# One row of 32 attention steps over two layers, with routing and experts spread between its units

## The edit

The two rows of 16 steps become one row of 32 steps (160 units), and `scores_q` and `max_turn` look ahead over the layers' border. Within a unit `scores_q` now stands ahead of `scores_k`. The product with values is cut into four pieces (one for each key tile), one behind each of the first four units; the copy of the product follows in the fifth unit and the normalisation one step later. Routing of a batch, its layer-0 experts, and its layer-1 input stages are spread over the units that follow its last step of layer 0: routing over 10 units, 17 expert stages over 17, the input over 10, and the next unit holds the first layer-1 `scores_q` of that batch. The experts' hidden tiles leave the buffer of the weights and share memory with `slots`. Layer 1's `load_operands` of batch 2 is issued ahead of the expert weights. Counters that assumed the old order are taken from two tables, `NORM` and `RESIDUAL`; where a hunk only swaps such an index it is left out.

```diff
--- before.py
+++ after.py
@@ -53,6 +53,10 @@
 
 COUPLES = (((0, 0, 0),), ((0, 1, 0), (0, 3, 384)), ((1, 0, 0),), ((1, 1, 0), (1, 3, 384)),
            ((0, 2, 0), (1, 2, 256)))
+
+
+WHERE = {(2 * pr + v, j): (2 * k + v, c0) for k, jobs in enumerate(COUPLES) for pr, j, c0 in jobs for v in range(2)}
+READY = [max(WHERE[h, j][0] for h in range(GH)) + 1 for j in range(NI)]
 
 
 
@@ -160,7 +164,9 @@
 
         kflat = kop[:].rearrange("p a h t -> p a (h t)")
         qflat = qop[:].rearrange("p a h t -> p a (h t)")
-        slots = [sb(f"slots{k}", [P, NI, NE, CAPACITY], BF16) for k in range(2)]
+        shared = [sb(f"shared{k}", [P, NI * NE * CAPACITY // 2]) for k in range(2)]
+        slots = [t[:].bitcast(BF16).rearrange("p (i e n) -> p i e n", i=NI, e=NE) for t in shared]
+        hid0 = [t[:, 0:FC[0] * T].rearrange("p (f n) -> p f n", f=FC[0]) for t in shared]
         slotsT = [kflat[0:CAPACITY, 0,:], kflat[0:CAPACITY, 1,:], qflat[0:CAPACITY, 0,:], qflat[0:CAPACITY, 1,:]]
         slotsT = [t.rearrange("p (e t) -> p e t", e=NE) for t in slotsT]
         bufT = pw[:, 0:5,:].rearrange("p a n -> p (a n)").rearrange("p (e b n) -> p e b n", e=NE, b=B)
@@ -299,18 +305,18 @@
                     sp.dma_start(w2_0.rearrange("p e k n -> p (e k) n"),
                                  a["L0_ffn_W2"].rearrange("e (k p) n -> p (e k) n", p=P)).then_inc(ld_moe, 16)
                 write_parts(L, 2)
+                load_operands(L, 2)
                 if L == 1:
                     sp.wait_ge(acc_step, B * NE * NI)
                     for e in range(W_SLOTS):
                         load_expert(e)
-                load_operands(L, 2)
                 write_parts(L, 3)
                 load_operands(L, 3)
             for e in range(W_SLOTS, NE):
                 load_expert(e)
             ov = out.rearrange("b (i p) c -> b p i c", p=P)
             for b in range(B):
-                sp.wait_ge(x_done, (2 * LAYERS - 1) * B + b + 1)
+                sp.wait_ge(x_done, RESIDUAL[1, 1, b] + 1)
                 sp.dma_start(ov[b], x[:, b * NI:(b + 1) * NI,:]).then_inc(stored, 16)
             sp.wait_ge(stored, 16 * B)
 
...
@@ -487,7 +493,7 @@
                 b, e = divmod(n, NE)
                 for f in range(FC[0]):
                     src = next_bank()
-                    nc.scalar.activation(pw[:, (n % 3) * FC[0] + f,:], src[:], ACT.Relu,
+                    nc.scalar.activation(hid0[n % 2][:, f,:], src[:], ACT.Relu,
                                          bias=b1[0][:, e, f:f + 1]).then_inc(hidden0, 1)
 
             def dispatch(b, k):
...
@@ -704,27 +710,23 @@
                             if half == 1 and nth == len(jobs) - 1:
                                 last.then_inc(bank_full, 1)
 
-            def weigh(L, s):
+            def weigh(L, s, j):
 
                 b, g = divmod(s, NG)
                 gs = L * STEPS + s
-                if g == 0:
-                    pe.wait_ge(v_ready, NI * (L * B + b + 1))
-                if gs >= 1:
-                    pe.wait_ge(pv_copied, gs)
-                pe.wait_ge(weights, ST_UNITS * (gs + 1))
-                where = {}
-                for k2, jobs in enumerate(COUPLES):
-                    for pr, j, c0 in jobs:
-                        for v in range(2):
-                            where[2 * pr + v, j] = ((s % 2) * ST_UNITS + 2 * k2 + v, c0)
-                for j in range(NI):
-                    for h in range(GH):
-                        slot, c0 = where[h, j]
-                        col = (g * GH + h) * VW
-                        last = mm(pvb[32 * h:32 * h + 32, j * P:T], vaug[:, b * NI + j, col:col + 32],
-                                  pw[:, slot, c0:c0 + T - j * P], start=(j == 0), stop=(j == NI - 1))
-                last.then_inc(pv_done, 1)
+                if j == 0:
+                    if g == 0:
+                        pe.wait_ge(v_ready, NI * (L * B + b + 1))
+                    if gs >= 1:
+                        pe.wait_ge(pv_copied, gs)
+                pe.wait_ge(weights, ST_UNITS * gs + READY[j])
+                for h in range(GH):
+                    slot, c0 = WHERE[h, j]
+                    col = (g * GH + h) * VW
+                    last = mm(pvb[32 * h:32 * h + 32, j * P:T], vaug[:, b * NI + j, col:col + 32],
+                              pw[:, (s % 2) * ST_UNITS + slot, c0:c0 + T - j * P], start=(j == 0), stop=(j == NI - 1))
+                if j == NI - 1:
+                    last.then_inc(pv_done, 1)
 
             def normalise(L, s):
                 gs = L * STEPS + s
...
@@ -959,12 +961,13 @@
 
 
             def stat(L, half, b):
-                n = (2 * L + half) * B + b
-                if n < B:
+                n = NORM[L, half, b]
+                if L == half == 0:
                     v.wait_ge(ld_x[b], 16)
                 else:
-                    v.wait_ge(x_done, n - B + 1)
-                    v.wait_ge(ln_xn, NI * (n - B + 1))
+                    before_it = (L, 0, b) if half else (L - 1, 1, b)
+                    v.wait_ge(x_done, RESIDUAL[before_it] + 1)
+                    v.wait_ge(ln_xn, NI * (NORM[before_it] + 1))
                 for i in range(NI):
                     V.bn_stats(stats[:, b, i,:], x[:, b * NI + i,:]).then_inc(ln_stat, 1)
                 for i in range(NI):
...
@@ -1345,28 +1348,30 @@
 
 
 def routing_stages(L, b):
-    out = norm_stages(L, 1, b) + [("logits", L, b), ("route_exp", L, b), ("route", L, b), ("gates", L, b)]
-    return out + ([("gate_turn", b), ("acc_start", b)] if L == 0 else [("position", b)])
+    out = norm_stages(L, 1, b) + [SPACE, ("logits", L, b), SPACE, ("route_exp", L, b), SPACE, ("route", L, b),
+                                  ("gates", L, b), SPACE, SPACE]
+    return out + ([("gate_turn", b), SPACE, ("acc_start", b)] if L == 0 else [("position", b)])
 
 
 LEAD = 3
-
-
-def attention_step(L, s, extras):
-    base = []
-    for u in range(len(COUPLES)):
-        base.append(("scores_k", L, s, u))
-        if s + LEAD < STEPS:
-            base.append(("scores_q", L, s + LEAD, u))
-        if u == 2 and s + LEAD - 1 < STEPS:
-            base.append(("max_turn", L, s + LEAD - 1))
-        if s and u == 1:
-            base.append(("weigh", L, s - 1))
-        if s and u == 2:
-            base.append(("weigh_copy", L, s - 1))
-        if s and u == 3:
-            base.append(("normalise", L, s - 1))
-    return with_extras(base, extras)
+UNITS = len(COUPLES)
+
+
+def attention_unit(gs, u):
+
+    out, (L, s) = [], divmod(gs, STEPS)
+    if gs + LEAD < LAYERS * STEPS:
+        out.append(("scores_q", *divmod(gs + LEAD, STEPS), u))
+    out.append(("scores_k", L, s, u))
+    if u == 2 and gs + LEAD - 1 < LAYERS * STEPS:
+        out.append(("max_turn", *divmod(gs + LEAD - 1, STEPS)))
+    if gs and u < NI:
+        out.append(("weigh", *divmod(gs - 1, STEPS), u))
+    if gs > 1 and u == 1:
+        out.append(("normalise", *divmod(gs - 2, STEPS)))
+    if gs and u == 4:
+        out.append(("weigh_copy", *divmod(gs - 1, STEPS)))
+    return out
 
 
 def first_scores(L):
@@ -1378,25 +1383,20 @@
     return out
 
 
-def attention_stages(L, more):
-
+def experts_of(b):
     out = []
-    pending = []
-    for s in range(STEPS):
-        extras = list(more.get(s, []))
-        b, r = divmod(s, NG)
-        if b:
-            done = routing_stages(L, b - 1)
-            extras = {0: [], 1: [("out_turn", L, b - 1), ("project", L, b - 1)] + done[:2], 2: done[2:7],
-                      3: done[7:]}[r] + extras
-        out += attention_step(L, s, extras)
+    for n in range(b * NE, (b + 1) * NE):
+        if n == b * NE:
+            out.append(("hidden", n))
+        out += ([("hidden", n + 1)] if n + 1 < (b + 1) * NE else []) + [("outputs", n)]
     return out
 
 
-def tail_stages(L):
-
-    return ([("weigh", L, STEPS - 1), ("weigh_copy", L, STEPS - 1)],
-            [("normalise", L, STEPS - 1), ("out_turn", L, B - 1), ("project", L, B - 1)] + routing_stages(L, B - 1))
+def spread(more, first, end, stages):
+
+    n = end - first
+    for k in range(n):
+        more.setdefault(first + k, []).extend(stages[len(stages) * k // n:len(stages) * (k + 1) // n])
 
 
 def order():
@@ -1406,44 +1406,36 @@
     one, two = input_stages(0, 0), input_stages(0, 1)
     out += one[:6] + [("widen",)] + one[6:9] + n[1][1:3] + one[9:] + n[1][3:] + two[:3]
     out += [("modulation", 1)] + with_extras(first_scores(0), two[3:] + [stage for both in zip(n[2], n[3]) for stage in both if stage != SPACE])
-    factors = [[("gate_factors", L, half) for half in range(2)] for L in range(LAYERS)]
-    two, three = input_stages(0, 2), input_stages(0, 3)
-    out += attention_stages(0, {0: two[:5], 1: two[5:10], 2: two[10:], 3: factors[0], 4: three[:5], 5: three[5:10],
-                                6: three[10:], 7: factors[1] + [("low_rank",)]})
-
-    now, tail = tail_stages(0)
-    out += now
-    groups = []
-    for b in range(B):
-        for e in range(NE):
```

(58 more changed lines are left out.)

## The program it belongs to

```python
x = L0_attn_x
# sa, ca, ga, sb, cb, gb: shifts, scales and gates of layer 0, from silu(L0_c) @ L0_wmod
h = _layernorm(x) * (1 + ca) + sa
x = x + ga * _L0_attn_ref(h, ...)     # scores = q k^T / sqrt(8), causal softmax, times v, @ W_o
h = _layernorm(x) * (1 + cb) + sb
x = x + gb * _L0_ffn_ref(h, ...)
    # gate = softmax of the top 2 of h @ Wr + br
    # h1 = relu(h @ W1[e] + b1[e]);  y[e] = h1 @ W2[e] + b2[e];  out = sum_e gate[:, e] * y[e]
# the same for layer 1, with its own weights
h = _layernorm(x) * (1 + ca) + sa
x = x + ga * _L1_attn_ref(h, ...)     # low-rank weights added, 16 heads, causal softmax
h = _layernorm(x) * (1 + cb) + sb
x = x + gb * _L1_ffn_ref(h, ...)      # top 2 of 8 experts, capacity int(512 / 8 * 1.25) = 80
```

## Baseline

| what | value |
|---|---|
| time, median of 3 runs (lowest to highest) | 708.42 us (708.16 to 714.69) |
| profiled execution: its own time / its span | 708.34 us / 706.6 us |
| mean granted TensorE clock | 0.875 |
| TensorE busy | 594.5 us (84%) |
| VectorE busy | 450.8 us (64%) |
| ScalarE busy | 322.7 us (46%) |
| GpSimd busy | 97.5 us (14%) |
| products with values (L725), first to last start | 82.3 to 593.0 us |
| of this, the 1024 matmuls' busy time | 96.3 us |
| Exp of the scores (L452) x320, busy | 173.3 us |

### Profiler output for the unedited kernel

How to read it: one execution, slowest core, us unless ns; L and a number is a source line. 1 busy time by engine, 2 the same in 40 slices (tenths; PEclk the granted TensorE clock), 3 DMA queues, 4 the chain that set the end, 5 groups by cost and what they waited for, 6 DMA issues and landing times.

```text
span 706.6 us, 15723 instructions
## 1 busy us (share of the span) xinstructions
PE 594.5 (84%) x6356; PEld 389.0 (55%) x6356; DVE 450.8 (64%) x1213; ACT 322.7 (46%) x594; POOL 97.5 (14%) x161
## 2 busy tenths in 40 slices
PE   4776887879888789999998868898888878989995
PEld 2544445446544447677665634565454534767884
DVE  4779866877896424445567687878778463461436
ACT  1212545544654753354433355665645553445330
POOL 5003211211121200000101131212120110000000
PEclk9655879987988999999999977999997867789999
DMA  7454622113100000003322161141100000001212
GB/s 199 122 169 125 165 58 80 48 48 91 32 5 3 4 1 1 1 7 85 114 76 85 39 175 38 42 136 44 34 5 3 3 3 1 1 1 32 60 31 60
DMA packets 43279, 39.34 MB, mean 56 GB/s; under 512 B 5692, under 2 KB 40892, under 8 KB 43196
## 3 DMA queue, kind: packets, MB, share of 16 engines
q1 hardware_dynamic: 40136, 37.54, 18.9%
q0 software_dynamic: 3072, 0.80, 0.6%
HBM read 24.03 MB, written 14.22 MB: 54 GB/s over the span
## 4 chain that ended last, share of the span: by engine, by line
PE 65%; DVE 18%; ACT 8%; issue 6%; DMA 2%; POOL 1%; DVEq 0%; ACTq 0%
PE pvb L725 13%; PE pair L808 8%; PE bank L799 8%; PE bank L696 6%; ACT pw L452 4%; PE pair L667 3%; PE bank L854 3%; PE pair L879 2%; DVE negmax L1066 2%; PE bank L820 2%; PE bank L847 2%; DVE negmax L1064 2%; PE bank L702 2%; PE pair L609 2%; DVE negmax L1060 2%
## 5 line engine op out<-in xcount | busy, mean ns | idle before, releaser
L452 ACT ACTIVATE pw<-bank 128x512 f32<-128x512 f32 x320 | 173.3, 594 | 133.7 <-PE bank L702 132.1
L696 PE MATMUL bank<-qop,kop 55*128 55x384 bf16 (+3 forms) x512 | 76.7, 329 | 37.5 <-ACT pw L452 35.6
L667 PE MATMUL pair<-kop,qop 55*128 55x384 bf16 (+3 forms) x512 | 79.1, 337 | 26.6 <-DVE negmax L1068 12.0
L725 PE MATMUL pvb<-pw,vaug 128*32 128x512 f32 (+3 forms) x1024 | 96.3, 526 | 1.4 <-ACT pw L452 1.4
L1064 DVE TENSOR_REDUCE negmax<-pair 128x2 f32<-128x1024 f32 x64 | 78.0, 1218 | 29.8 <-PE pair L673 29.8
L1215 DVE SCALAR_TENSOR_TENSOR xn<-pair,gate,xn 128x128 f32<-128x128 f32 x128 | 36.0, 343 | 62.9 <-PE pair L808 62.9
L490 ACT ACTIVATE pw<-bank,rest 128x512 f32<-128x512 f32 x64 | 43.6, 686 | 62.6 <-PE bank L799 62.3
L808 PEld LDWEIGHTS pair<-w,pw 128*128 128x128 f32 x512 | 62.1, 192 | 15.6 <-issue 13.4
L1066 DVE TENSOR_REDUCE negmax<-pair 128x2 f32<-128x768 f32 x64 | 60.9, 951 | 12.5 <-PE pair L673 12.3
L725 PEld LDWEIGHTS pvb<-pw,vaug 128*32 128x32 f32 x1024 | 34.3, 126 | 57.1 <-issue 50.6
L808 PE MATMUL pair<-w,pw 128*128 128x128 f32 x512 | 62.4, 275 | 0.7 <-DVE negmax L1068 0.7
(11 more groups left out here) (177 smaller groups left out, 855.6 us busy)
## 6 DMA issues: line engine op xcount, KB each, us to landing
qop<-scr_q SPq DMA_DIRECT2D x64, 102.0 KB
scr_q<-parts SPq DMA_DIRECT2D x48, 128.0 KB, 2.4
scr_k<-parts SPq DMA_DIRECT2D x48, 128.0 KB, 2.4
kop<-scr_k SPq DMA_DIRECT2D x64, 96.0 KB
w<-in_L_ffn_W SPq DMA_DIRECT2D x16, 256.0 KB, 3.3
x<-in_L_attn_x SPq DMA_DIRECT2D x4, 256.0 KB, 8.4
qop<-scr_m POOLq DMA_DIRECT2D x64, 6.0 KB, 1.9
w<-in_L_ffn_W SPq DMA_DIRECT2D x1, 1024.0 KB, 9.9
```

The source lines that it names most:

```text
L452: nc.scalar.activation(pw[:, (s % 2) * ST_UNITS + 2 * k + v,:], src[:], ACT.Exp, scale=SCALE)\
L667: mm(u[:, v, c0:c0 + n], qop[rows, b % 2, 2 * g + pr, i * P:(i + 1) * P], kop[rows, b % 2, 2 * g + pr, 0:n], start=True, stop=False)
L696: mm(dst[v][:, c0:c0 + n], kop[rows, b % 2, 2 * g + pr, j * P:(j + 1) * P], qop[rows, b % 2, 2 * g + pr, j * P:T], start=True, stop=False)
L725: last = mm(pvb[32 * h:32 * h + 32, j * P:T], vaug[:, b * NI + j, col:col + 32], pw[:, slot, c0:c0 + T - j * P], start=(j == 0), stop=(j = ...
```

## A guess before measuring

TensorE was taken to bound the kernel, unevenly, idling in attention on Exp and row maxima. Terms of -20, -10, -10 and +20 us, with 5 us more from the layers' border, gave 25 us less: 684 us, range 658 to 712.

## Timing with the edit

The edit cost 0.64% of the run time.

The kernel after takes 713.39 us (median of 20 runs), the kernel before 708.44 us; the ratio is 1.0064 with a 95% interval of 1.0034 to 1.0095. It is slower by 0.6%. Ratios here compare only the runs in the faster of two states, so they can differ by up to 1% from the quotient of two medians. The profiled execution of the kernel after has a span of 709.9 us at a mean granted clock of 0.888, where the kernel before had 706.6 us at 0.875.

A forecast was written before the change was run, and what follows sets the result against it.

The forecast's parts named there:

- product with values in four pieces: In 18 attention steps without expert stages, the cut product and `scores_q` ahead of `scores_k` give Exp time: about -10 us.
- merging the rows: waits filled, clock, border: Attention steps mixed with expert stages: filled waits -20 us, kept clock -10 us, layers' border gap 5 us less; -35 us.
- waits filled: In the 13.6 attention steps that take expert stages, independent matmuls fill TensorE's waits: about -20 us.
- border: At the border between the two layers, the gap gives 5 us more of gain.
- stalls at layer 1's operands: Before each batch's first layer-1 `scores_q`, TensorE waits for key writes and loads: 4 stalls of about 5 us, +20 us.
- put down to the clock: If mixed steps keep the expert stretch's clock, their 13.6 x 9 us of attention work shrinks by up to a tenth: -10 us.

## Looking back

### Why the prediction was wrong

The prediction was 684 us, a gain of 25 us; the kernel after took 713.39 us and was 0.6% slower than before. It had named the gains and the new stall; the gain was put too large and the stalls too small, and the sum changed its sign.

The main cause of the outcome is the DMA round trip of layer 1's score operands, which the new order puts on TensorE's path. The queries and keys of a batch go to DRAM in parts and come back rearranged; the new list ends a batch's layer-1 input one unit ahead of the matmuls that read the loaded operands. TensorE takes its instructions in order and stands still: 27.2 us of waiting for the key loads, which the kernel before doesn't have. When layer 1 loaded layer 0's operands instead, so that nothing had to be waited for, the kernel took 680.94 us, 4.5% less than before; when only the distance was made five units instead of one, by spreading the experts over 12 units instead of 17, it took 690.59 us.

Step by step, with ratios to the kernel before turned into us on 708.44:

| step of the prediction | forecast | measured | by |
|---|---|---|---|
| product with values in four pieces | -10 | -12 | the product cut in the kernel before, ratio 0.983 |
| merging the rows: waits filled, clock, border | -35 | -20 | the kernel after with layer 0's operands in layer 1, ratio 0.9548, less the line above |
| stalls at layer 1's operands | +20 | +37 | the kernel after, ratio 1.0064, against 0.9548 |
| sum | -25 | +5 | the kernel after, ratio 1.0064 |

By the intervals of the ratios each of the first three measured figures is uncertain by 6 to 9 us, the sum by 2 us. So two steps failed, merging by about 15 us and the stalls by about 17 us, and which of them by more isn't shown.

The term for the cut came out in size. It costs TensorE time and gives back more: at a granted clock of 1.00 the product of a step took 2.36 us in one piece and 1.06 + 0.85 + 0.64 + 0.43 = 2.98 us in four by its records, whose ends are modelled (2.30 and 2.70 us counted to the start of the next matmul), yet with the product cut in the kernel before the wait for Exp fell from 35.6 to 19.0 us, and TensorE's idle time fell by 14.6 us where its busy time rose by 8.0 us. The agreement is in part luck: the forecast counted 18 of the 32 steps and `scores_q` ahead of `scores_k`, and this version cuts the product in all 32 and leaves that order as it was. In the merged row the cut matters more: with the product put back into one piece there, the kernel took 742.06 us, and 706.27 us when layer 1 also loaded layer 0's operands, against 680.94 us with the cut. That is no gain over the kernel before (ratio 1.0011): merging without the cut gives nothing even where no operand is waited for, and the table's split between cut and merging holds only for the order in which it takes them.

The term for merging was mis-sized. Its largest part, 20 us of waits filled, came from the idle time of an attention step, put at 1.3 to 1.9 us (the windows of the kernel before give 1.5 to 1.9, which changes nothing in the sum). The fill itself worked: without the operand waits, the wait for Exp is 5.8 us. But other waits came in: 10.0 us of TensorE waiting for the routing gates (0.6 before) and 6.5 us waiting for the copy of the product; why these are longer in the merged row was not tried. The part of it that was put down to the clock didn't come: comparing the profiled kernels before and without the operand waits, the score matmuls took 6.2 us less (267.6 to 261.4 us), but the expert matmuls took 6.0 us more (123.7 to 129.7 us). The experts had run at a granted clock of 1.00, or 2.4 GHz, in a stretch of their own; the mixed stretches from 220 to 460 us were granted 0.89 to 0.97. Mixing spread the clock rather than raising it.

The term for the stalls was mis-sized too. It had four stalls of about 5 us: a round trip of about 8 us, less one unit of work. Three were right: 5.1, 4.8 and 4.7 us. The round trip from the last split part of the keys to the first matmul took 8.7 to 9.3 us in all four batches, but not by the parts of the forecast: that had 3.84 us for issuing six key writes, 1.8 us until they land and 3 us for the loads, where batch 0 took 2.25 us for the write, 1.1 us of issue and 5.60 us for the load. That the total fits is in part luck. The fourth stall was 11.8 us. The chains of waits of the kernel after show why, for batch 1 and for batch 3 (start, us, what):

```profile
338.42 1.72 DMA scr_m<-mT
...
341.49 1.18 POOL parts L383
...
346.02 5.39 DMA kop<-scr_k
351.41 0.05 issue
351.46 0.61 PE pair L673 x2
```

```profile
503.36 2.42 DMA scr_m<-mT
...
507.12 1.18 POOL parts L383
...
511.67 5.92 DMA kop<-scr_k
517.59 0.05 issue
517.64 0.61 PE pair L673
```

TensorE's last matmuls ahead of these two stalls, from its timeline (start, length, instruction):

```profile
344.59 2.05 PE L810 MATMUL pair<-w,shared 128*128 128x128 f32 x16
...
505.60 0.22 PE L708 MATMUL bank<-bits,wide 64*128 64x64 bf16 x4
```

In batch 1 the last split of the keys (L383) ends at 342.66 us, and TensorE has work until 346.64 us, the experts of batch 2 (L810) among it: 4.0 us of the round trip are hidden, as in batches 0 and 2 (3.9 and 4.0 us). Behind batch 3 no experts are left, and the last units before the stall are plain attention: TensorE runs out of work at 505.82 us, 2.5 us before the split ends at 508.30 us. That is 6.5 of the 7.0 us by which this stall is longer than batch 1's; the slower load is the rest. So the forecast failed where it gave every stall the same unit of work to hide behind.

All but the first of these stalls hold a second round trip. In batches 1 to 3 the last split of the keys is GpSimd's, as is the round trip of the row maxima through DRAM (`scr_m`, L365 to L370) that `max_turn` issues. GpSimd waits for that write before it comes to the split, which so began 2.8, 2.8 and 3.5 us after ScalarE had written its input. This is nearly the same in the three batches, so it doesn't set the last stall apart; with five units of distance it still stands ahead of the split, and 1.7 us of key waits are left in layer 1. What the split on another engine would give was not tried. The Trainium skill, on the page "DMA: Bandwidth & Descriptors", section "Anatomy of one DMA — SWDGE (gpsimd) path", puts a fixed part of about 2.0 us on such a transfer whatever its size. The trace is near it: the row maxima's 12 KB took 1.72, 1.71 and 2.42 us in the three batches.

A stall also costs behind its end. Windows of the kernel after around the last one (start:end, us, busy by engine with TensorE first, granted clock, DMA share, GB/s):

```profile
495.00:505.00 10.00, 8.40 (x143) 4.69 (x137) 9.06 (x15) 8.44 (x17) 1.72 (x2) 1.00 0.26 68
505.00:518.00 13.00, 1.18 (x27) 0.78 (x28) 3.75 (x9) 1.58 (x3) 2.21 (x3) 0.68 0.45 122
518.00:523.00 5.00, 5.00 (x52) 1.78 (x48) 2.52 (x3) 1.91 (x4) 0.00 (x0) 0.50 0.37 106
523.00:530.00 7.00, 7.00 (x79) 4.30 (x75) 2.97 (x5) 3.17 (x7) 0.54 (x1) 0.98 0.22 67
```

TensorE ran at 1.00 ahead of the stall, and for the 5 us behind it at 0.50, 1.2 GHz: the first piece of the product took 1.93 us there, against 1.06 us at full clock. The Trainium skill, page "TensorE: Matmul & The Clock Gate", section "What's actually happening", says that the throttled state is the default and activity releases it; the trace agrees, 0.50 right behind 11.8 us without a matmul and 0.98 in the next stretch. Behind the first stall (5.1 us) a stretch of 5 us was at 0.73.

What stays open: taking away the operand waits brought 32 us in the medians with the cut product and 36 us with the product in one piece, more than the 27.2 us of waiting. The clock behind the stalls may be part of it, but it isn't shown: between the two profiled executions with the cut product the span fell by only 24.9 us (709.9 to 685.0), and TensorE's busy time rose by 3.6 us. Of the 23.4 us of extra idle time when the product is put back into one piece 16.1 us are explained, and the 10 us between the version with five units of distance and the one without the dependence were read from its waits, not tried alone.

### What to carry to other kernels

When two stages that ran one after the other are woven into one list, every transfer that used to have a whole stage to land in gets a distance in units: read the whole round trip from the trace, from the last producer to the first consumer (here 9.0 us), and put at least that much of other work between the two, counted in the units that hold the least work. Look at the end of the list above all, where the work that filled the earlier gaps has run out: the same round trip made a stall of 11.8 us there, and of about 5 us before. And check that an engine's idle time is gone rather than renamed: here it was 112.1 us before and 113.7 us after, with different names.

### What was not expected of the hardware

By its records the product in four pieces took 2.98 us of TensorE a step and in one piece 2.36 us, both at a granted clock of 1.00 and with the same 32 matmul records. In the trace of the kernel before they stand as one group, in the kernel after as four groups of eight (start, us, engine, line, operation, tiles, form, count), first before:

```profile
188.56 2.36 PE L725 MATMUL pvb<-pw,vaug 128*32 128x512 f32 x32
```

and then after, one step's four pieces:

```profile
497.56 1.06 PE L726 MATMUL pvb<-pw,vaug 128*32 128x512 f32 x8 [0.43 <-ACT oT L480]
...
499.35 0.85 PE L726 MATMUL pvb<-pw,vaug 128*32 128x384 f32 x8
...
501.90 0.64 PE L726 MATMUL pvb<-pw,vaug 128*32 128x256 f32 x8
...
503.52 0.43 PE L726 MATMUL pvb<-pw,vaug 128*32 128x128 f32 x8
```

Ends of matmuls are modelled in the trace, so the 0.62 us is a reading, not a measurement of TensorE. Counted from each group's start to the start of the next matmul, the four pieces take 1.00 + 0.78 + 0.57 + 0.35 = 2.70 us and the one piece 2.30 us (next starts at 498.56, 500.13, 502.47 and 503.87 us, and at 190.86 us), which leaves 0.40 us a step. That matmuls on the four column strips overlap from piece to piece when they stand back to back, while each piece alone pays its own end, would explain it; this was argued from these rows and not tried by itself.
